# A fused attention block on one core: the first output between the sixth and the seventh score, and a new order of work in the first and the last two steps

### What is the reference?

```python
def L0(Q, K, V, W_q, W_k, W_v, W_o, w1, b1, w2, b2):      # 8 heads of 16
    Qh = (Q @ W_q).reshape(b, lq, H, DK); Kh = (K @ W_k).reshape(b, lk, H, DK)
    Vh = (V @ W_v).reshape(b, lk, H, DV)
    attn = softmax(einsum('bqhd,bkhd->bhqk', Qh, Kh) / sqrt(DK))
    X = Q + einsum('bhqk,bkhd->bqhd', attn, Vh).reshape(b, lq, H * DV) @ W_o
    h = relu(X @ w1.T + b1)
    return h @ w2.T + b2 + X
def L1(H_real, H_fake):
    weights = softmax(einsum('brd,bfd->brf', H_real, H_fake))
    return H_real + einsum('brf,bfd->brd', weights, H_fake)
out = L1(L0(x, ctx, ctx, ...), ctx)
```

### What was edited?

Output 0 of the previous batch is issued between the scores 5 and 6, into the bank `late[0]`, as soon as relu 2 has read it. Scores 6 and 7 then go to `early[0]` and `early[1]`, once exp 0 and exp 1 have read these. Output 3 uses `late[0]` too, so the next query projection waits for `out_done` instead of `h_done`. In the first step ScalarE does `bias_x1` and `relu(1)` before it rounds the last of w2 and x, and `relu(2)`, all eight exps and `relu(3)` before `round_h(1)`. In the step with b = 14 VectorE does `split_h(3)` before `invert(0)` and `begin_side` after `split_attn`; in the last step it does the sums of h before the outputs, and `split_h(3)` after output 0. In these two steps GpSimd does `split_late_h(4)` before the keys, and `copy_u2` waits for `out_done`.

```diff
@@ -194,8 +194,11 @@
         odds = bank("odds")
 
 
-        score_banks = early + [evens, odds, late[0], early[0]]
-        out_banks = [early[1], early[2], early[3], early[1]]
+
+        score_banks = early + [evens, odds, early[0], early[1]]
+        first_score_banks = early + [evens, odds, late[0], early[0]]
+        out_banks = [late[0], early[2], early[3], late[0]]
+        last_out_banks = [late[0], early[2], early[3], evens]
         wo_banks = [early[2], early[3], late[1], odds]
         down_banks = [early[0], early[1], late[1], late[0]]
 
@@ -565,10 +568,12 @@
                 if has_late:
                     split_late_h(2)
                     sum_last_h()
+                    if not has_next:
+                        split_late_h(4)
                     pool.wait_ge(keys_rounded, b + 1)
                     nc.gpsimd.tensor_tensor(keys_lo[:, :], keys[p][:, :], keys_hi[:, :].bitcast(fp32), SUB).then_inc(keys_split, 1)
                     pool.wait_ge(keys_split, b + 1)
-                    for n in range(4, 7):
+                    for n in range(4 if has_next else 5, 7):
                         split_late_h(n)
                 if has_early:
                     for c in range(CHUNKS):
@@ -683,6 +688,9 @@
                 def copy_u2():
                     if has_next:
                         act.wait_ge(q_rows_split, a + 1)
+                    else:
+
+                        act.wait_ge(out_done, CHUNKS * b)
                     act.wait_ge(down_mm, 7 * b + 3)
                     nc.scalar.copy(down_banks[3][:, :], down_banks[2][:, :]).then_inc(u2_copied, 1)
 
@@ -712,7 +720,7 @@
                     if first and i == 0:
                         act.wait_ge(w2_split, 7)
                         act.wait_ge(out_stored, 32)
-                    bank = score_banks[i] if has_late else early[i % 4]
+                    bank = early[i % 4] if not has_late else first_score_banks[i] if first else score_banks[i]
                     nc.scalar.activation(probs[0:KEYS, HEAD_ORDER[i], :], bank[0:KEYS, :], ACT.Exp, scale=SCALE).then_inc(exp_done, 1)
 
                 def late_exps(n_late, half=None):
@@ -777,28 +785,37 @@
                     late_exps(b - 1)
                 relu(0)
                 if first:
+                    bias_x1()
+                    relu(1)
+                    copy_maxima()
                     round_w2(6)
-                if first:
-                    copy_maxima()
                 if has_next:
                     round_x()
                 if not first:
                     round_late_probsT(b - 1)
                     if has_early:
                         copy_maxima()
-                relu(1)
+                    relu(1)
                 round_h(0)
-                bias_x1()
-                round_h(1)
-                relu(2)
-                if has_early:
-                    for i in range(4):
+                if first:
+                    relu(2)
+                    for i in range(HEADS):
                         exp(i)
-                relu(3)
-                if has_early:
-                    for i in range(4, HEADS):
-                        exp(i)
+                    relu(3)
+                    round_h(1)
                     part_evens()
+                else:
+                    bias_x1()
+                    round_h(1)
+                    relu(2)
+                    if has_early:
+                        for i in range(4):
+                            exp(i)
+                    relu(3)
+                    if has_early:
+                        for i in range(4, HEADS):
+                            exp(i)
+                        part_evens()
                 round_h(2)
                 round_h(3)
                 if not has_early:
@@ -995,7 +1012,8 @@
 
                 def out(o, c):
                     dve.wait_ge(out_mm, CHUNKS * o + c + 1)
-                    nc.vector.tensor_tensor(x2T[:, c, :], out_banks[c][:, :], x2T[:, c, :], ADD).then_inc(out_done, 1)
+                    bank = (out_banks if has_early else last_out_banks)[c]
+                    nc.vector.tensor_tensor(x2T[:, c, :], bank[:, :], x2T[:, c, :], ADD).then_inc(out_done, 1)
 
                 def half_out(n, half):
 
@@ -1049,16 +1067,19 @@
                 split_h(0)
                 sum_h(0)
                 split_h(1)
-                if not first:
+                if has_early and not first:
                     out(b - 1, 0)
                     out(b - 1, 1)
                 sum_h(1)
-                if not first:
+                if has_early and not first:
                     out(b - 1, 2)
                     out(b - 1, 3)
                 sum_h(2)
                 if not has_early:
+                    out(b - 1, 0)
                     split_h(3)
+                    for c in range(1, CHUNKS):
+                        out(b - 1, c)
                     begin_corner()
                     begin_side()
                     for n in range(4):
@@ -1075,21 +1096,26 @@
                     half_out(1, 1)
                     return
                 merge_heads()
+                if not has_next:
+                    split_h(3)
                 invert(0)
-                split_h(3)
                 if has_next:
+                    split_h(3)
                     split_q_rows(a + 1, late[0])
                 invert(1)
                 begin_corner()
                 swap_inverses(0)
                 divide(0)
-                begin_side()
+                if has_next:
+                    begin_side()
                 swap_inverses(1)
                 divide(1)
                 x2(0)
                 x2(1)
                 split_attn(0)
                 split_attn(1)
+                if not has_next:
+                    begin_side()
                 x2(2)
                 x2(3)
                 for c in range(CHUNKS):
@@ -1218,12 +1244,13 @@
                             pe.wait_ge(max_loaded, 32 * a)
                         if i == 5 and not first:
                             pe.wait_ge(late_T_split, b)
-                        if i == 6:
+                        if i == 6 and first:
                             pe.wait_ge(h_done, CHUNKS * b + 3)
-                        if i == 7:
-                            pe.wait_ge(exp_done, HEADS * a + 1)
+                        elif i >= 6:
+                            pe.wait_ge(exp_done, HEADS * a + (1 if first else i - 5))
+                        bank = first_score_banks[i] if first else score_banks[i]
                         slot, rows = h % SLOTS, slice(SECOND * (h // SLOTS), SECOND * (h // SLOTS) + ROWS + 1)
-                        nc.tensor.matmul(score_banks[i][0:KEYS, :], k_score[rows, slot, :], q_stack[rows, slot, :],
+                        nc.tensor.matmul(bank[0:KEYS, :], k_score[rows, slot, :], q_stack[rows, slot, :],
                                          start=True, stop=True).then_inc(score_mm, 1)
                     else:
                         if i < 4:
@@ -1287,8 +1314,6 @@
                     else:
 
                         pe.wait_ge(h_late_split, 4 * b + [2, 1, 4, 3][n - 3])
-                    if n == 1 and not first:
-                        pe.wait_ge(out_done, CHUNKS * b)
                     if n == 2:
                         pe.wait_ge(u1_copied, b + 1)
                     if n == 4:
@@ -1335,12 +1360,15 @@
                     if c == 0:
                         pe.wait_ge(late_T_split, o + 1)
                         pe.wait_ge(keys_split, o + 1)
-                    if c < 3 and has_early:
+                    if c == 0:
+                        pe.wait_ge(h_done, CHUNKS * b + 3)
+                    if c in (1, 2) and has_early:
                         pe.wait_ge(exp_done, HEADS * a + c + 2)
-                    if c == 3:
+                    if c == 3 and has_early:
                         pe.wait_ge(out_done, CHUNKS * o + 1)
+                    bank = (out_banks if has_early else last_out_banks)[c]
                     cols = slice(c * PART, (c + 1) * PART)
-                    three_passes(out_banks[c][:, :], [((keys_hi[:, cols], keys_lo[:, cols]), (late_probsT_hi[:, :], late_probsT_lo[:, :]))]).then_inc(out_mm, 1)
+                    three_passes(bank[:, :], [((keys_hi[:, cols], keys_lo[:, cols]), (late_probsT_hi[:, :], late_probsT_lo[:, :]))]).then_inc(out_mm, 1)
 
                 def half_output(n, half):
 
@@ -1399,10 +1427,15 @@
                 up(2)
                 up(3)
                 if has_early:
-                    for i in range(HEADS):
+                    for i in range(6):
                         score(i)
                 if not first:
-                    for c in range(CHUNKS):
+                    output(b - 1, 0)
+                if has_early:
+                    score(6)
+                    score(7)
+                if not first:
+                    for c in range(1, CHUNKS):
                         output(b - 1, c)
                 if not has_early:
```

(5 more changed lines are left out.)

### What does the profiler show before the change?

One profiled execution on the slowest core, in us unless ns is written; L12 is line 12 of the kernel. 1 busy time (PEld: TensorE's weight loads), 2 busy tenths in 40 slices (PEclk: granted clock), 3 DMA queues, 4 the chain that ended last, 5 costly groups with the idle time before them and its releaser, 6 DMA issues.

```text
span 698.6 us, 12615 instructions
## 1 busy us (share of the span) xinstructions
PE 671.9 (96%) x4236; PEld 561.9 (80%) x4236; DVE 486.1 (70%) x745; ACT 405.6 (58%) x827; POOL 321.6 (46%) x254
## 2 busy tenths in 40 slices
PE   5999899999999999999999999999999999999987
PEld 5887596978879797988879697887969797786876
DVE  5584675759587676959587676958667685866654
ACT  4746728374673847566473838467384845637351
POOL 3739534634543453554444363454345354422430
PEclk9999999999999999999999999999999999999999
DMA  9796252427244252626245242725425262521011
GB/s 319 255 249 196 75 134 78 117 76 193 75 151 116 86 129 84 162 75 182 84 134 133 76 117 78 189 75 162 105 89 127 91 154 76 172 38 62 15 60 61
DMA packets 43216, 84.71 MB, mean 121 GB/s; under 512 B 11345, under 2 KB 23073, under 8 KB 39577
## 3 DMA queue, kind: packets, MB, share of 16 engines
q1 hardware_dynamic: 42761, 83.64, 40.9%
q10 hardware_dynamic: 432, 0.77, 0.3%
HBM read 50.96 MB, written 33.18 MB: 120 GB/s over the span
## 4 chain that ended last, share of the span: by engine, by line
PE 77%; DMA 8%; ACT 7%; issue 2%; SPq 2%; DVE 1%; POOL 1%; ACTq 0%; POOLq 0%
PE early L1307 12%; PE late L1307 10%; PE evens L1321 8%; PE late L1106 8%; PE late L1108 7%; PE late L1107 7%; DMA xT<-xT_dram 7%; PE early L1106 4%; PE early L1107 3%; PE early L1108 3%; PE evens L1248 2%; ACT x1T L697 2%; PE early L1199 2%; PE odds L1248 2%; PE early L1226 2%
## 5 line engine op out<-in xcount | busy, mean ns | idle before, releaser
L522 POOL TENSOR_TENSOR xT_lo<-xT,xT_hi 128x512 fp32r<-128x512 f32 x60 | 82.5, 1407 | 82.8 <-ACT xT_hi L692 82.8
L576 POOL TENSOR_TENSOR x1T_lo<-x1T,x1T_hi 128x512 fp32r<-128x512 f32 x64 | 79.6, 1274 | 85.2 <-ACT x1T_hi L749 85.2
L1106 PE MATMUL late<-x1T_hi,w1T_hi 128*128 128x512 f32 x256 | 102.2, 399 | 2.7 <-ACT hT L662 2.7
L1107 PE MATMUL late<-x1T_lo,w1T_hi 128*128 128x512 f32 x256 | 100.3, 392 | 0.0
L1108 PE MATMUL late<-x1T_hi,w1T_lo 128*128 128x512 f32 x256 | 100.1, 391 | 0.0
L533 POOL TENSOR_TENSOR hT_lo<-inv_sum,hT_hi 128x512 fp32r<-128x512 f32 x16 | 20.7, 1296 | 157.7 <-ACT hT_hi L676 157.7
L893 DVE TENSOR_REDUCE neg_max<-early 128x4 f32<-128x480 f32 x128 | 75.1, 650 | 8.7 <-PE early L1199 6.9
L749 ACT CAST x1T_hi<-x1T 128x512 fp32r<-128x512 f32 x64 | 39.3, 620 | 65.5 <-DVE x1T L1012 63.6
L1307 PE MATMUL early<-hT_hi,w_hi 128*128 128x256 f32 x256 | 72.8, 284 | 1.6 <-POOL hT_lo L533 1.6
L1307 PE MATMUL early<-hT_lo,w_hi 128*128 128x256 f32 x256 | 72.4, 283 | 0.0
L1307 PE MATMUL early<-hT_hi,w_lo 128*128 128x256 f32 x256 | 72.4, 283 | 0.0
(11 more groups left out here) (211 smaller groups left out, 1711.4 us busy)
## 6 DMA issues: line engine op xcount, KB each, us to landing
outT_dram<-x2T SPq DMA_DIRECT2D x64, 256.0 KB, 2.1
xT<-xT_dram SPq DMA_DIRECT2D x15, 1024.0 KB, 5.5
q_stack<-q_kept SPq DMA_DIRECT2D x30, 384.0 KB, 5.7
q_kept<-wo SPq DMA_DIRECT2D x30, 256.0 KB, 2.3
late_keysT<-ctxT_dram SPq DMA_DIRECT2D x17, 240.0 KB, 2.5
q_kept<-wq SPq DMA_DIRECT2D x15, 256.0 KB, 2.4
keys<-ctx_dram SPq DMA_DIRECT2D x16, 240.0 KB, 6.4
k_stack<-k_kept SPq DMA_DIRECT2D x30, 90.0 KB, 2.5
```

The costliest lines, as they stand in the source:

```text
L522: nc.gpsimd.tensor_tensor(xT_lo[:, c, :], xT[p][:, c, :], xT_hi[:, c, :].bitcast(fp32), SUB).then_inc(x_split, 1)
L576: nc.gpsimd.tensor_tensor(x1T_lo[:, c, :], x1T[:, c, :], x1T_hi[:, c, :].bitcast(fp32), SUB).then_inc(x1_split, 1)
L1106: nc.tensor.matmul(out, w_hi, m_hi, start=first and n == 0, stop=False)
L1107: nc.tensor.matmul(out, w_hi, m_lo, start=False, stop=False)
```

### How long did it take before?

| | before |
|---|---|
| median time | 698.35 us |
| the profiled execution's own time, and its span | 700.38 us, 698.6 us |
| TensorE busy | 671.9 us (96% of the span) |
| VectorE busy | 486.1 us (70%) |
| ScalarE busy | 405.6 us (58%) |
| GpSimd busy | 321.6 us (46%) |
| share of the chain that ended last: TensorE, DMA, ScalarE | 77%, 8%, 7% |
| mean granted TensorE clock | 0.998 |

### Did it help?

Change in run time: -0.9%.

| | before | after |
|---|---|---|
| median time of five executions each | 698.35 us (698.28 to 701.01) | 693.62 us (690.85 to 694.07) |
| ratio after to before | | 0.991, 95% interval 0.988 to 0.994 |
| the profiled execution's own time, and its span | 700.38 us, 698.6 us | 692.49 us, 690.7 us |
| TensorE busy | 671.9 us (96%) | 667.3 us (97%) |
| VectorE, ScalarE, GpSimd busy | 486.1, 405.6, 321.6 us | 484.9, 405.6, 320.5 us |

The kernel became 0.9% faster by the means: the ratio compares the means of the five executions, 699.30 and 693.01 us, which are 6.3 us apart. The medians are 4.7 us apart, the two profiled executions 7.9 us. Where that spread comes from is the subject of the last two experiments. The mean granted TensorE clock was 0.998 and 1.000 in the two profiled executions.

What follows compares the result with a forecast made beforehand. TensorE, busy 96% of the span, was taken to bound the kernel. Gains of 4.9 us (middle steps), 2.5 us (first) and 1.8 us (last two) sum to 9.2 us: 698.35 to 689.2 us, range 685.0 to 694.0 us.

Steps and rivals of the forecast that it cites:

- That only gaps of TensorE can be won back: Whole kernel: TensorE is busy 96% of the span and its matmuls stay, so only its gaps can shrink.
- The middle steps: 14 steps with scores and an output: output 0 fills score 7's gap, output 1 moves forward; 0.35 us each, 4.9 us.
- The first step: ScalarE's new order removes three TensorE gaps, 4.4 us; later VectorE work gives back 1.9 us; 2.5 us kept.
- The last two steps: Earlier splits remove 4.4 us of product waits, but down(5) waits for GpSimd's last splits; 1.8 us kept.
- The way to the other side: Scores 6, 7 and query projection stall TensorE 0.6 us more in 14 steps; first step's gain lost; 700 us.

Runs made afterwards that it cites:

- the last two experiments: Loads of the next x halved to 512 KB from the third batch on, in the kernel before (692.69 us) and in the changed kernel (686.46 us).

### Why the kernel became 0.9% faster and not 1.3%

The prediction was 689.2 us, 9.2 us less than before, within 685.0 to 694.0 us. Measured were 698.35 and 693.62 us in the medians (4.7 us) and a ratio of the means of 0.991 (6.3 us). The result lies in the range, 0.4 us from its upper end. The main cause of the gain is the swap of output 0 and the scores 6 and 7 in the 14 middle steps. It gives about 0.23 us per step: from the first score to the weighing of the values an undisturbed step takes 4.50 us instead of 4.73 us, and with the swap alone put back it takes 4.74 us and the 14 steps were 3.2 us longer. VectorE's and GpSimd's order in the last two steps gives about 1.8 us, and ScalarE's order in the first step about 1 us. With the load of x halved in both kernels, which takes away most of the spread between executions, the medians are 692.69 and 686.46 us: 6.2 us, and the parts in the traces are 3.5 us for the middle steps (0.1 us of it from the order in the step with b = 14), 1.7 us for the last and 1.0 us for the first. So of the 9.2 us forecast 3 us are missing, about half of them in the middle steps and half in the first.

**That only gaps of TensorE can be won back** was right. TensorE's matmuls are the same, and all three parts are gaps of it. In the middle steps the profile counts them as busy, since score 7 started 0.38 us behind a matmul shown as 0.39 us.

**The middle steps were put at 0.35 us each, 4.9 us together; they gave 0.23 us and 3.2 to 3.5 us.** The argument was that score 7's wait for exp 0 would be filled by output 0, and that output 1 could then move forward until exp 2 frees its bank, 0.4 us at most. Output 1 did move, from 2.54 us behind the first score to 2.21 us: 0.33 us. So the move of output 1 was sized nearly right, at 0.35 us. The step that failed is that the rest of the row would keep its length behind it. Output 1 now starts right after two scores and takes 0.81 us to the start of output 2 (390.74 - 389.93), where behind output 0 it took 0.70 us (435.23 - 434.53). This takes back 0.11 us of the 0.33 us. The bound was wrongly named, too: with exps 0 to 2 done on half their columns (half of these heads' softmax left out), so that exp 2 ends over half a microsecond earlier, output 1 still starts 2.21 us behind the first score. So exp 2 does not bind after the change, and it is in part luck that output 1 moved by nearly the forecast amount. What is left is the row of matmuls itself, in which a change between scores (49 rows) and outputs (120 rows) takes 0.32 to 0.43 us to the next start instead of 0.23 us. This is argued; no run took such a change away, and why it takes longer was not tried.

**The first step was put at 2.5 us (4.4 us of waits removed, 1.9 us given back); it gave 1.0 us.** The mechanism was right in both directions, and both sizes were off. With the load of x halved in both kernels, 2.3 us were won up to the weighing of the values and 1.3 us given back behind it. The step that failed is that the new order would take away all of the three gaps (1.2 us for relu 1, 1.1 us for relu 2, 2.1 us before the values). The wait before the values fell only from 2.1 to 1.5 us, since the exps still begin no earlier than the scores. And the two relu gaps were not all ScalarE's order: with that order put back alone they were 0.58 and 0.60 us, and the stretch was 0.8 us longer and not 2.1 us. The rest belonged to the one profiled execution. For the first gap ScalarE waited 0.49 us for x there; for the second a low part on VectorE took 1.48 us instead of 0.88 us, which varies between executions and is not explained. What is given back is, as argued, the work of VectorE that comes late: a wait of 1.3 us before the last product (for x2T), and in two of the five traces with the new order another of 0.7 us for the low part of h.

**The last two steps were put at 1.8 us; they gave 1.7 us in the last and 0.1 us in the one before.** Size and mechanism were right. The waits for VectorE's low part of h (1.2 and 1.6 us) are gone. As argued, GpSimd gives part of it back. In the step with b = 14 TensorE waits 0.69 and then 0.90 us for it, and in the last step 0.68 us, before its last products, while the keys are split. With the two orders put back alone, the last step took 40.18 us against 38.15 us.

**The way to the other side** (scores 6 and 7 and the query projection tied to later events, 0.6 us more per step, 700 us) did not come. Neither the scores 6 and 7 nor the query projection stands in the list of TensorE's waits after the change. The wait for relu 2 that score 6 had now falls on output 0.

**What was not foreseen is the spread.** The kernel before ran in 695.3 to 704.4 us over 23 executions on one chip. Most of it comes from when x lands. ScalarE rounds x ahead of relu 1 and relu 2. Where it waited for x up to 1.7 us a step kept its shortest form; from about 1.9 us on, the relus, the exps and TensorE were late. Over 14 steps this was 6.2 us in the profiled execution before and 6.3 us in the one after, and under 4 us in another. With the load of x halved (so that later batches are computed from a mixture) the spread was 2.1 us before and 1.7 us after the change, and both kernels became some 6 to 7 us faster. The difference between them was 6.3 us (means) with full loads and 6.2 us with half ones, so the change did not move that delay. The two profiled executions lie 7.9 us apart because 1.1 us of the first step's gaps and 0.7 us of the prologue belong to those two executions.

### What carries over to other kernels?

When one producer has to wait for a bank, another one's work can be put into the gap, but count how often TensorE then changes from one kind of matmul to the other: here a third of the 0.33 us won was lost again right behind such a change. Before gaps of a single execution are added up as the cost of an order, look at what else their engine waited for in that execution: half of two gaps here was a load that landed late and a VectorE instruction that was slow in that one execution. And where the spread between executions is as large as the change, compare the traces stretch by stretch, in their undisturbed form, or take away the source of the spread in both kernels.

### What did the runs show of the hardware?

The load of 1 MB of x took 4.7 us at the least, 5.7 us in the median and 9.6 us at the most from issue to landing in the changed kernel (the longest is the first one, in the prologue; in the steps it was up to 8.0 us). The load of 512 KB had a median of 4.1 us:

```profile
xT<-xT_dram SPq DMA_DIRECT2D x15, 1024.0 KB, 5.7
```

```profile
xT<-xT_dram SPq DMA_DIRECT2D x13, 512.0 KB, 4.1
```

The Trainium skill, "DMA: Bandwidth & Descriptors", section "Anatomy of one DMA — SWDGE (gpsimd) path", gives a fixed cost of about 2.0 us and the bytes over 436 GB/s. An estimate by that page is 4.4 us for 1 MB and 3.2 us for 512 KB; the quickest loads, 4.7 us and 3.6 us, come near to it, and the spread above it, up to 5 us, is not in it. That page speaks of loads issued by GpSimd, and these were issued by SyncE.
